# Adaptive-norm block with linear attention and routed experts: last middle group in two parts, transposes three tiles early, slot sum in one operation, u1 ahead of the statistics

## The diff under test

Four things. (1) In the middle stage `u1` of group g+2 is issued on VectorE between `x1` and the statistics of group g, where it stood behind the statistics. (2) The last group goes from the residual update to the logits in two halves of two tiles, the second half normalised and scaled on VectorE and transposed into another PSUM bank; the logits of the group before the two last ones are moved ahead of a transpose. (3) In the expert loop the gathered tiles are transposed and copied three tiles ahead, not two. (4) `gidx` is made from PSUM by one reduction, where a copy, an addition and a cast stood.

```diff
--- before.py
+++ after.py
@@ -118,7 +118,7 @@
         lo = sb("lo", [P, NT]); hi = sb("hi", [P, NT])
         lob = sb("lob", [P, NT], BF16); hib = sb("hib", [P, NT], BF16); count2 = sb("count2", [P, P, 2], BF16)
         val = sb("val", [P, 5, NT], BF16)
-        inv = sb("inv", [P, 3, NI]); idf = sb("idf", [P, NT])
+        inv = sb("inv", [P, 3, NI])
         gidx = sb("gidx", [P, NT], I32)
         flag = sb("flag", [P, NT]); wslot = sb("wslot", [P, NI])
         expf = sb("expf", [P, B, TB]); item = sb("item", [P, NT], BF16)
@@ -173,8 +173,8 @@
             silu_exp silu_done mod_cols cols_ready mod_rows rows_read sums_ready wmT_ready wmT_done wmw1_ready wmx_done qb_ready prep_done rows_done
             stats1 rs1 xn1 tx hT_done q_ready neg_done exp_done feat_done tf ft_done gt_done
             ks_done gts_done kv_ready kvt_done mall_ready mall_done
-            den_ready z_done qp_done tq qT_done y1_ready m1_ready relu0 y2_ready sq1 sq2 u1_done u2_done yr_done x1_done
-            stats3 rs3 nm_done xn3 tx3 h2_done lg_ready
+            den_ready z_done qp_done tq qT_done y1_ready m1_ready relu0 y2_ready sq1 sq2 u1_done u2_done yr_done x1_done x1_half
+            stats3 rs3 nm_done xn3 xn3_last tx3 h2_done h2_last lg_ready
             lmax exp2 probs prt_ready counts totals keys low_ready klo_ready over_ready sover_ready thr_bits thr_ready rsum_ready base_ready
             tab_done h2t_done acounts
             rank_ready rbase_ready slot_ready hi_ready inv_ready ohw_ready slots_done items_done
@@ -358,6 +358,11 @@
                 gp.wait_ge(S["stats3"], g + 1)
                 rsqrt(rs[:, g, :], mv[:, g, :, 1], ve[:, g, :], 1.0, LN_EPS, GT).then_inc(S["rs3"], 1)
 
+            def rs3_half(h):
+                g, ts = G - 1, slice(2 * h, 2 * h + 2)
+                gp.wait_ge(S["stats3"], G + h)
+                rsqrt(rs[:, g, ts], mv[:, g, ts, 1], ve[:, g, ts], 1.0, LN_EPS, 2).then_inc(S["rs3"], 1)
+
             def h2tok(g):
                 gp.wait_ge(S["xn3"], g + 1)
                 if g:
@@ -370,8 +375,11 @@
                     qprime(s)
                 if s == G + 2:
                     yrs(G - 1)
-                if 0 <= s - 4 < G:
+                if 0 <= s - 4 < G - 1:
                     rs3(s - 4)
+                if s - 4 == G - 1:
+                    rs3_half(0)
+                    rs3_half(1)
                 if 0 <= s - 3 < G - 1:
                     yrs(s - 3)
             gp.wait_ge(S["keys"], 1)
@@ -508,17 +516,25 @@
                 act.wait_ge(S["nm_done"], g + 1)
                 if g == 0:
                     act.wait_ge(S["gt_done"], G)
-                for t in range(GT):
+                for t in range(GT if g < G - 1 else 2):
                     last = act.activation(xn[:, g, t, :], x_sb[:, g * GT + t, :], ACT.Identity, bias=nm[:, g, t:t + 1],
                                           scale=rs[:, g, t:t + 1])
                 last.then_inc(S["xn3"], 1)
 
-            for s in range(G + 7):
-                if 0 <= s - 6 < G:
+            def a_h2_first():
+                act.wait_ge(S["tx3"], G)
+                act.wait_ge(S["lg_ready"], G - 2)
+                act.activation(h2T[:, (G - 1) % 2, 0:2 * P], pT[:, 0:2 * P], ACT.Identity, bias=colm[:, 2, B - 1:B],
+                               scale=colm[:, 3, B - 1:B]).then_inc(S["h2_done"], 1)
+
+            for s in range(G + 6):
+                if s == G + 4:
+                    a_xn3(G - 1)
+                if 0 <= s - 6 < G - 1:
                     a_h2(s - 6)
                 if 0 <= s - 1 < G:
                     a_qT(s - 1)
-                if 0 <= s - 5 < G:
+                if 0 <= s - 5 < G - 1:
                     a_xn3(s - 5)
                 if s == 2:
                     a_gts(1)
@@ -530,6 +546,7 @@
                 if 0 <= s - 3 < G:
                     a_square(s - 3, 1, "y2_ready", "sq2")
 
+            a_h2_first()
             act.wait_ge(S["lmax"], 1)
             act.activation(pe_[:, :, :, :].rearrange("p b e t -> p (b e t)"), m1[:, :, :, :].rearrange("p b e t -> p (b e t)"),
                            ACT.Exp).then_inc(S["exp2"], 1)
@@ -593,12 +610,13 @@
 
             act.wait_ge(S["items_done"], 1)
             a_xt(0)
+            a_xt(1)
             a_gelu(0)
-            a_xt(1)
+            a_xt(2)
             for i in range(NI - 1):
                 a_gelu(i + 1)
-                if i + 2 < NP:
-                    a_xt(i + 2)
+                if i + 3 < NP:
+                    a_xt(i + 3)
 
 
         @block.tensor
@@ -757,7 +775,24 @@
                     mm = te.matmul(pL[:, k * E:(k + 1) * E], h2T[:, g % 2, t * P:(t + 1) * P], wg[:, :], start=True, stop=True)
                 mm.then_inc(S["lg_ready"], 1)
 
-            for s in range(2, G + 8):
+            def p_tx3_half(h):
+                if h == 0:
+                    te.wait_ge(S["xn3"], G)
+                    te.wait_ge(S["h2_done"], G - 1)
+                else:
+                    te.wait_ge(S["xn3_last"], 1)
+                for t in range(2 * h, 2 * h + 2):
+                    mm = te.transpose((pT, pF)[h][:, t * P:(t + 1) * P], xn[:, G - 1, t, :], ident[:, :])
+                mm.then_inc(S["tx3"], 1)
+
+            def p_lg_half(h):
+                te.wait_ge(S["h2_done"], G) if h == 0 else te.wait_ge(S["h2_last"], 1)
+                for t in range(2 * h, 2 * h + 2):
+                    k = (G - 1) * GT + t
+                    mm = te.matmul(pL[:, k * E:(k + 1) * E], h2T[:, (G - 1) % 2, t * P:(t + 1) * P], wg[:, :], start=True, stop=True)
+                return mm
+
+            for s in range(2, G + 5):
                 if s < G:
                     p_den(s)
                 if 0 <= s - 1 < G:
@@ -766,16 +801,21 @@
                     p_kv(1)
                 if s == 4:
                     p_mall(1)
-                if s == G + 5:
-                    p_lg(G - 2)
+                if s == G + 4:
+                    p_lg(G - 3)
                 if 0 <= s - 6 < G:
                     p_tx3(s - 6)
                 if 0 <= s - 2 < G:
                     p_y1(s - 2)
                 if 0 <= s - 3 < G:
                     p_y2(s - 3)
-                if 0 <= s - 7 < G and s != G + 5:
+                if 0 <= s - 7 < G - 3:
                     p_lg(s - 7)
+            p_tx3_half(0)
+            p_lg(G - 2)
+            p_tx3_half(1)
+            p_lg_half(0)
+            p_lg_half(1).then_inc(S["lg_ready"], 1)
 
 
             def d_up(k):
@@ -905,11 +945,12 @@
             p_weights(0)
             e_now = p_up(0)
             p_xt(1)
+            p_xt(2)
             p_weights(1)
             for i in range(NI):
                 e_next = p_up(i + 1) if i + 1 < NI else None
-                if i + 2 < NP:
-                    p_xt(i + 2)
+                if i + 3 < NP:
+                    p_xt(i + 3)
                 p_down(i, e_now)
                 e_now = e_next
 
@@ -1075,12 +1116,51 @@
                     if n == 0:
                         link(last)
                 last.then_inc(S["x1_done"], 1)
-                if g == G - 1:
-                    v_xn3(G - 2)
+
+            def v_stats3(g):
                 dve.wait_ge(S["x1_done"], g + 1)
                 stats(g, "stats3")
 
-            for s in range(G + 6):
+            def v_x1_half(h):
+                g, ts = G - 1, range(2 * h, 2 * h + 2)
+                for u, n in ((u1[:, g % 3], 0), (u2[:, g % 2], GT)):
+                    for t in ts:
+                        x1 = x_sb[:, g * GT + t, :]
+                        last = dve.scalar_tensor_tensor(x1, u[:, t, :], yr[:, g % RY, n + t:n + t + 1], x1, ALU.mult, ALU.add)
+                    if n == 0:
+                        link(last)
+                if h == 0:
+                    last.then_inc(S["x1_half"], 1)
+                    dve.wait_ge(S["x1_half"], 1)
+                else:
+                    last.then_inc(S["x1_done"], 1)
+                    dve.wait_ge(S["x1_done"], G)
+                for t in ts:
+                    last = dve.bn_stats(bn[:, g, t, :], x_sb[:, g * GT + t, :])
+                link(last)
+                for t in ts:
+                    last = dve.bn_aggr(mv[:, g, t, :], bn[:, g, t, :])
+                last.then_inc(S["stats3"], 1)
+
+            def v_last():
+                g = G - 1
+                dve.wait_ge(S["yr_done"], G)
+                v_x1_half(0)
+                v_xn3(G - 2)
+                v_x1_half(1)
+                dve.wait_ge(S["rs3"], G)
+                dve.scalar_tensor_tensor(nm[:, g, 0:2], mv[:, g, 0:2, 0], -1.0, rs[:, g, 0:2], ALU.mult, ALU.mult).then_inc(S["nm_done"], 1)
+                dve.wait_ge(S["rs3"], G + 1)
+                for t in (2, 3):
+                    last = dve.tensor_scalar(xn[:, g, t, :], x_sb[:, g * GT + t, :], mv[:, g, t, 0:1], rs[:, g, t:t + 1],
+                                             ALU.subtract, ALU.mult)
+                last.then_inc(S["xn3_last"], 1)
```

(20 more changed lines are left out.)

## The program it belongs to

```python
# x: (2, 2048, 128), eight heads of 16, eight experts of 128 -> 256 -> 128
h = layernorm(x) * (1 + ca) + sa
# linear attention
q = h @ Wq; feat = elu(q) + 1; V = q / L
KV = einsum('nshd,nshv->nhdv', feat, V)
Z = 1 / (einsum('nlhd,nhd->nlh', feat, feat.sum(1)) + 1e-6)
msg = (einsum('nlhd,nhdv,nlh->nlhv', feat, KV, Z) * L).reshape(B, L, D) @ Wm
a = h + LN(msg, g1, b1) + LN(relu(msg @ W1) @ W2, g2, b2)
x = x + ga * a                                   # x1 in the kernel
h = layernorm(x) * (1 + cb) + sb
# routed experts
probs = softmax(h @ Wg)                          # 4096 rows x 8 experts
sel = top 512 rows of each expert (T // E)
tok2exp = argmax of probs over the experts that selected the row, over all if none did
weights = probs[row, tok2exp]
out[row] = weights * (gelu(h @ W1[e]) @ W2[e])   # e = tok2exp
x = x + gb * out
```

## Where the time went without the edit

| | |
|---|---|
| time, median of 3 runs | 255.93 us (255.24 to 256.08) |
| profiled execution, its own time | 255.26 us |
| its span in the profile | 253.5 us |
| granted TensorE clock, mean | 0.878 |
| TensorE busy | 186.8 us (74%) |
| VectorE busy | 177.6 us (70%) |
| ScalarE busy | 124.7 us (49%) |
| GpSimd busy | 130.9 us (52%) |

### Profiler output for the unedited kernel

One profiled execution on the slowest core, in us unless ns is written; L12 is line 12 of the kernel. 1 busy time (PEld: TensorE's weight loads), 2 busy tenths in 40 slices (PEclk: granted clock), 3 DMA queues, 4 the chain that ended last, 5 costly groups with the idle time before them and its releaser, 6 DMA issues.

```text
span 253.5 us, 4470 instructions
## 1 busy us (share of the span) xinstructions
PE 186.8 (74%) x1151; PEld 143.7 (57%) x1151; DVE 177.6 (70%) x659; ACT 124.7 (49%) x394; POOL 130.9 (52%) x205
## 2 busy tenths in 40 slices
PE   0688889979699779754868668989787759778600
PEld 0435758757677568654625253757666648667500
DVE  1779988999997767777188887999568943334400
ACT  2049985537379777855278677333333323233100
POOL 8747402224446643372049950004777877777771
PEclk9999999999989989995555665999999997999965
DMA  5793000000100000000005671000665576445110
GB/s 159 217 329 126 3 1 0 3 0 1 41 3 0 1 3 0 1 0 0 3 0 173 202 201 46 0 3 22 187 188 167 148 198 187 136 132 150 66 52 21
DMA packets 22009, 20.09 MB, mean 79 GB/s; under 512 B 2464, under 2 KB 19360, under 8 KB 21984
## 3 DMA queue, kind: packets, MB, share of 16 engines
q1 hardware_dynamic: 18752, 14.03, 18.6%
q0 software_dynamic: 2240, 5.51, 7.2%
q10 hardware_dynamic: 992, 0.27, 0.5%
HBM read 13.51 MB, written 6.29 MB: 78 GB/s over the span
## 4 chain that ended last, share of the span: by engine, by line
DVE 37%; PE 30%; POOL 10%; issue 8%; ACT 8%; DMA 3%; SPq 1%; POOLq 1%; DVEq 0%
PE pH L882 8%; DVE x_sb L1074 7%; DVE scr L1155 6%; PE pQ L795 4%; DVE bn L929 3%; ACT u L592 3%; DMA hid<-in_L_ffn_W_dram 3%; POOL yr L272 3%; DVE t L1026 3%; POOL out_dram L390 2%; PE pL L757 2%; PE pQ L625 2%; POOL rs L272 2%; DVE x_sb L1027 2%; DVE rows L937 2%
## 5 line engine op out<-in xcount | busy, mean ns | idle before, releaser
L386 POOL DMA_INDIRECT rows<-table_dram,gidx x28 | 30.1, 1074 | 33.1 <-DVE gidx L1249 24.8
L882 PE MATMUL pH<-x_sb,hid 128*128 (+1 forms) x140 | 25.1, 304 | 11.4 <-ACT x_sb L588 8.1
L592 ACT ACTIVATE u<-pH 128x256 f32<-128x256 f32 x35 | 13.4, 383 | 38.2 <-PE pH L882 38.2
L390 POOL DMA_INDIRECT out_dram<-rows,gidx x28 | 27.6, 984 | 8.5 <-issue 6.7
L1296 DVE SCALAR_TENSOR_TENSOR t<-pQ,wslot,scr 128x128 f32<-128x128 f32 x35 | 12.3, 350 | 24.1 <-PE pQ L891 23.6
L882 PEld LDWEIGHTS pH<-x_sb,hid 128*128 128x128 f32 x140 | 18.9, 196 | 16.9 <-issue 16.6
L891 PE MATMUL pQ<-ew,u 128*128 (+1 forms) x140 | 22.2, 283 | 0.1
L346 POOL TENSOR_TENSOR scr<-feat,z 128x512 f32<-128x512 f32 x8 | 9.6, 1201 | 23.0 <-DVE z L1053 23.0
L271 POOL TENSOR_SCALAR ve<-mv 128x4 f32<-128x4 f32 x16 | 3.3, 204 | 32.6 <-DVE mv L932 32.5
L891 PEld LDWEIGHTS pQ<-ew,u 128*128 128x128 f32 x140 | 19.2, 199 | 0.5 <-issue 0.3
L512 ACT ACTIVATE rows<-x_sb,nm,rs 128x128 f32<-128x128 f32 x32 | 13.2, 482 | 12.5 <-DVE nm L1067 12.4
(11 more groups left out here) (299 smaller groups left out, 508.8 us busy)
## 6 DMA issues: line engine op xcount, KB each, us to landing
hid<-in_L_ffn_W_dram SPq DMA_DIRECT2D x35, 128.0 KB, 2.3
table_dram<-x_sb SPq DMA_DIRECT2D x9, 256.0 KB, 2.8
x_sb<-in_L_attn_x_dram SPq DMA_DIRECT2D x8, 256.0 KB, 7.6
table_dram<-rows SPq DMA_DIRECT2D x7, 256.0 KB, 2.3
ew<-in_L_ffn_W_dram SPq DMA_DIRECT2D x2, 512.0 KB, 8.3
w1d<-in_L_ffn_W_dram SPq DMA_DIRECT2D x1, 1024.0 KB, 10.1
rows<-table_dram,gidx POOLq DMA_INDIRECT x28, 3.2
out_dram<-rows,gidx POOLq DMA_INDIRECT x28
```

The costliest lines, as they stand in the source:

```text
L386: gp.indirect_dma_start(row[:, t, :], None, table[:, :], bass.IndirectOffsetOnAxis(gidx[:, t:t + 1], 0), bounds_check=B * L - 1, oob_is_er ...
L390: gp.indirect_dma_start(out.rearrange("b l d -> (b l) d"), bass.IndirectOffsetOnAxis(gidx[:, t:t + 1], 0), row[:, t, D:2 * D], None, bound ...
L592: act.activation(eh[:, i % 2, :], pH[i % 2][:, 0:F], ACT.Gelu).then_inc(S["eh_done"], 1)
L882: mm = te.matmul(pH[i % 2][:, f * P:(f + 1) * P], wcur[:, i % RW, f * P:(f + 1) * P], xt[:, bass.ds(i - e, 1), :], start=True, stop=True)
```

## On the chip

Run time went up by 0.68%.

The changed kernel took 258.47 us (median of 29 runs, 256.07 to 260.98) against 256.08 us before; the ratio is 1.0068, 95% interval 1.0046 to 1.0089, so about 1.7 us slower. The runs of the changed kernel fall in two bunches, eight at 256.1 to 256.5 us and 21 at 257.8 us and above; of the 29 runs before, five are above 257.7 us. So the size of the loss depends on the measure: 0.8 us from fastest run to fastest run, 1.7 us by the ratio, 2.4 us between the medians.

What follows compares the result with a forecast made beforehand. Limits taken: the VectorE-GpSimd cycle in the middle stage, the last logits before the softmax, GpSimd's issue from gathers to scatters. 255.93 + 3.3 - 1.4 - 0.45 = 257.4 us; predicted 257.3 us, range 254.6 to 258.9.

Steps and rivals of the forecast that it cites:

- u1 ahead of the statistics: Middle stage: u1 moves from VectorE's slack into the pacing VectorE-GpSimd cycle, for six groups; 6 x 0.55 = 3.3 us added.
- The rival that fell: Middle stage: cycle absorbs u1, 0.6 us extra in all; split tail gives 2 us; 254.1 us; faster by over 0.3%: 0.19.
- The halves: End of middle stage: eight logit matmuls leave the tail, normalising overlaps matmuls, TensorE's queue ends it; 1.4 us gained.
- The index: Before the first gather: index comes 0.46 us sooner, all on the path because GpSimd's gathers start on it; 0.45 us gained.
- Three tiles ahead: Expert loop: shorter waits for copied tiles, but GpSimd issues gathers to scatters without a pause, so nothing ends sooner; 0.

Runs made afterwards that it cites:

- eight profiles: One profile each of the kernel before, three ahead alone, halves alone, u1 put back, u1 ahead alone and two ahead in the changed kernel; two of the changed kernel.
- the second profile: The changed kernel run again with no edit; 258.2 us, median of 10, ratio 1.0046; the profiled execution took 255.95 us.

## Looking back

### Why the prediction came out: one cost, two gains, one open

The forecast was 257.3 us, slower by 1.4 us. Measured is a ratio of 1.0068 (1.0046 to 1.0089), slower by 1.7 us. The total and the direction came out, and so did the cause of the loss; one step was wrong about which engine ends the tail, and one part was put at nothing but gained when it was made alone.

**The main cause: u1 ahead of the statistics.** u1 is the VectorE product that empties a PSUM bank for TensorE's next message product (y1). The forecast said that a cycle of residual update, statistics, two inverse roots on GpSimd (rs3, then yr) and the next residual update paces the middle stage, so that u1 put into it costs its own time six times, 3.3 us. The cost is 2.97 us, and it is the main cause of the loss. In every profile with u1 behind the statistics it is 50.11 to 50.14 us from the first to the last residual update, and with u1 ahead 53.06 to 53.32. With u1 alone moved ahead the kernel took 259.08 us (ratio 1.0114 to before, 1.0053 to 1.0176), and with u1 alone put back the changed kernel took 254.27 us (0.9876, 0.9822 to 0.9931), faster than before the change. The fastest runs are 2.95 us apart in the first pair (258.31 and 255.36 us) and 3.0 us in the second (252.94 and 255.95 us). By the ratios the second pair is 4.4 us apart (1.0046 and 0.9876 of the same runs before); what lies beyond the cycle is not traced. The cycle grew by 0.47 us, not 0.55: from the start of the second half of the residual update to the start of the statistics it is 1.66 us with u1 between them and 1.17 without. u1 takes 0.60 us from its start to the next, but it starts 0.11 us sooner after the update than the statistics did; 0.02 us more comes back between the statistics and their aggregation (0.89 against 0.91 us). Only the first of the six cycles grew by more, 0.59 us.

**The rival that fell.** The other side was that an earlier u1 releases y1 and the squares on TensorE and ScalarE, and the cycle absorbs it. y1 did come 1.29 us earlier in the cycle (3.85 us after the residual update instead of 5.14), and nothing came of it: GpSimd takes its inverse roots in program order, so yr of the next group stands behind rs3 of this one, and that waits for the statistics. An earlier input gains nothing where it isn't the last one to come.

**The halves.** The forecast was 1.4 us; it is 1.10 us, in each of the five profiles that have them (11.14 to 11.16 us against 12.24 to 12.25). The step said that eight logit matmuls leave the tail and that TensorE's queue then ends it. The first half held, the second did not. From the last residual update to the end of the last logits it was 12.14 us before (113.35 to 125.49) and is 10.27 us now (116.02 to 126.29), so TensorE came 1.87 us sooner. But VectorE now ends the tail. Before, it made the gate rows (the factors of the last addition) while TensorE worked towards the logits, waited 5.12 us beyond, and began the softmax 0.11 us after the last logits. Now it has the second half to normalise and scale, the gate rows come behind that, and the softmax starts 0.88 us after the last logits: 0.77 of the 1.87 us is lost. That a move of the gate rows would give it back wasn't tried. The 1.7 us that the forecast gave the eight matmuls is their price at the lower clock: eight took 1.71 to 1.88 us in this tail, where the granted clock is 0.50 in both kernels, and 0.96 us at 88.98 us in the kernel before, where it is 1.00. By time alone the halves are unclear (0.9973, 0.9936 to 1.0011).

**The index.** Forecast 0.45 us, measured 0.43 us from the slot sum's start to the first gather (1.12 against 1.55 us; 1.11 to 1.13 us in each of four profiles with the one reduction, 1.55 to 1.56 us in each of four without). The first gather starts on it. No kernel with this part alone was timed.

**Three tiles ahead.** The forecast was 0, on the ground that GpSimd issues gathers and scatters without a pause. The ground held in the profiles: with this part alone TensorE's 8.1 us of waits for copied tiles went and the last piece's first product began 9.4 us earlier, and yet in every kernel with three ahead, from the first gather to the last scatter it stayed 73.0 to 73.8 us, against 73.4 to 74.3 with two. The figure of 0 did not hold when this part was made alone: 255.05 us, ratio 0.9940, 0.9912 to 0.9968. Taken out of the changed kernel it made no difference that could be measured (1.0078 for the kernel without it, 1.0068 with it, intervals overlapping). So the step is a miss or a half-miss: a gain of about 0.6% by one comparison and none by the other, and its place is in no profile. The cause stays open. With 1.5 us for it the kernel with u1 alone put back comes out (1.10 + 0.43 + 1.5 = 3.0 us faster than before, measured 3.2), but the changed kernel doesn't (2.97 - 3.03 = -0.1 us, measured +1.7). The Trainium skill, in Perfetto Trace Analysis, section DMA Instruction — SWDGE (GPSIMD), says that the recorded end of such an instruction is the end of writing its descriptors, not of the data's movement. This trace agrees in so far as a gather is recorded for 1.07 us in the mean and lands 3.3 us after its issue; so GpSimd's rows don't show when the last data land. From the start of the last scatter to the end of the span it is 5.8 to 5.9 us in all eight profiles, so in those executions the landing took no part in the difference.

**The sum.** Forecast +3.3 - 1.4 - 0.45 = +1.45 us; by stretches +2.97 - 1.10 - 0.43 = +1.44 us, with +1.7 us as the measured ratio has it. That the total is so near is in part luck: two errors of 0.3 us cancel. And the measured figure is itself loose. From fastest run to fastest run it is 0.8 us, between the medians 2.4 us, because 21 of the changed kernel's 29 runs lie at 257.8 us and above and only five of the 29 before lie above 257.7 us. Why its runs fall there more often no profile shows.

**What the single execution adds.** The first profile of the changed kernel is 5.3 us longer than the second, and 4.2 of them lie ahead of the first residual update. Of these, 1.6 us had come before y1 at 55.19 us (it starts at 53.59 us in the second profile). Then the granted clock of TensorE was 0.57 of full speed between 55 and 62 us (stretch, its length, busy time of PE, PEld, DVE, ACT and POOL, granted clock, DMA share, GB/s):

```profile
55.00:62.00 7.00, 6.81 (x24) 4.77 (x25) 6.12 (x11) 2.23 (x10) 1.58 (x1) 0.57 0.00 0
```

and two groups of its matmuls took nearly twice as long as in the kernel before (there 1.13 and 1.88 us), so that VectorE waited for the squares that ScalarE makes of their result:

```profile
55.19 2.04 PE L744 MATMUL pQ<-mall,qT 128*128 128x128 f32 x8 [0.99 <-DVE scr L1098]
...
57.03 3.62 PE L750 MATMUL pH<-qT,mall 128*128 128x512 f32 x4
...
63.89 0.69 DVE L1103 TENSOR_TENSOR u<-pQ,rC 128x512 f32<-128x512 f32 x1 [2.53 <-ACT sqj L503]
```

That is the lower of the two levels, 1.2 against 2.4 GHz, for most of that stretch, with TensorE busy for 6.81 of 7 us. In the 7 us ahead of it TensorE had been busy for 5.40 us; in the second profile it was busy for 5.20 us in the same stretch, and no fall came behind. The Trainium skill, TensorE: Matmul & The Clock Gate, section What's actually happening, has the gate take just two ratios, half and full; the mean of 0.57 in the trace agrees, as a stretch mostly at half. Each of the eight profiles has at least one fall of some 3 to 7 us between 54 and 114 us. Where TensorE's work was waited for it cost time, here 2.6 of the 4.2 us; in the middle stage of the second profile the clock was 0.52 between 75 and 82 us, and the cycles there took 8.30 and 8.29 us like the next. So it explains about half of what this one execution took longer. That it also makes the two bunches of times isn't shown.

### What to carry to other kernels

Find the cycle that paces a pipelined stage, two engines that idle only for each other, and count each operation in it once per group; an operation moved from the slack into the cycle costs most of its duration each time (here 0.47 of 0.60 us), however much sooner it releases another engine. When a tail is shortened on one engine, look at what another engine used to do in the wait that goes: here the gate rows took back 0.77 of 1.87 us. Judge a bundle of changes by its parts, since here one part outweighed what the others gained.

### What the runs showed of the hardware

The granted clock of TensorE fell to its lower level for some microseconds while the engine was busy for 6.81 of 7 us, and the same code had it at other moments in another execution. Ahead of the first residual update, where no kernel differs, the eight profiles differ by 4.2 us (62.94 to 67.16), 1.4 us without the longest. The middle stage, paced by VectorE and GpSimd, repeated to within 0.03 us in seven of the eight profiles, so a stretch can settle a difference of 0.1 us that the whole time, with a spread of 2 to 3 us, leaves unclear. In both kernels the first operation of a residual update on VectorE took 1.20 us, and the others like it 0.25 to 0.35 us, where a product of GpSimd (128x512, 1.06 us) had begun 0.07 us before it; where GpSimd had no such product, all four took 1.14 us together instead of 1.92. That is the difference between the longer and the shorter cycles of the middle stage (7.83 and 7.05 us before).
